# Re-placing seven kinds of side work in a selective-scan tower kernel's slot tables, and TensorE's transposes at a group's start

## The chip, the cores and the metric

The kernel runs on one core of a Trainium2 chip. The metric is the device time of one execution in microseconds. The engines are named as in the profile: PE is TensorE's matmul, PEld its weight load, DVE VectorE, ACT ScalarE, POOL GpSimd, SP SyncE (here only a queue of DMA issues).

## What is computed

A language-model tower of one layer over 8 sequences of 512 tokens: a rank-32 mixture embedding, a Mamba block behind a layer norm, and a dense layer with a routed low-rank part behind another. Cut to what matters here:

```python
h = einsum('c,cbsr,cdr->bsd', probs, take(E_in, x, axis=1), W_out)       # embedding
proj = layernorm(h) @ in_proj_w;  x, z = split(proj)                      # 2048 channels each
xc = silu(conv_b + sum_k conv_w[:, k] * shifted(x, k))
ssm = einsum('bdl,ed->ble', xc, x_proj_w)                                 # dt (64), B (16), C (16), each rms-normed
dt = softplus(dt_r @ dt_proj_w.T + dt_bias)
for n in range(16):                                                       # a scan over time for each state n
    state_n[t] = exp(dt * A[:, n]) * state_n[t-1] + dt * B[n] * xc
ys = sum_n C[n] * state_n
y = (ys + D * xc) * silu(z)
h = h + y @ out_proj_w.T
h = h + layernorm(h) @ W.T + b + (one of four low-rank products, chosen by a softmax gate)
```

## The kernel before

The work goes sequence by sequence; here a sequence is called a batch, and there are 8 (`b` = 0 to 7) and one pass more (`b` = 8) that only finishes the last. The 16 channel tiles of 128 lie in four groups of four (`GT = 4`). A batch has 64 steps: group `g = s // 16`, state `n = s % 16`. A step has four slots, one for each tile of the group, so a batch has 256 slots. In each slot ACT makes `exp(dt * A)` into one of two PSUM banks (`dA_ps`, line 1599), POOL makes `dt * xc * B` into one of six buffers (`dBx`, line 634), and DVE runs the scan of 512 time points over the two into one of nine buffers (`h_sb`, line 1260).

A step later PE turns the four scanned tiles into time-major form, four transposes for each block of 128 time points (`states_transposed`, line 748, into one of two PSUM banks `hT_ps`), and the sum over the states follows as `y_acc += C[n] * hT`: three blocks by DVE (`accumulate`, lines 1080 and 1073), the fourth by ACT (`scale_part`, line 1420) and POOL (line 567). DVE takes the blocks of step s at slots 4s+6, 4s+7 and 4s+8. ACT's exponential of slot k waits for the scan of slot k-2. The scans of a step's first two slots also wait for the transposes of earlier steps, since they overwrite those buffers.

At each group's start (`n` = 0) PE turns the finished `y_acc` back (`y_back`, line 761, two halves of two tiles), DVE adds `D * xc` (`gate`, line 1091, two in each of the last two slots of step n = 1), POOL multiplies by `silu(z)` (line 650), and it is stored. The first transposes of the new group use the same two banks and wait for gates 2 and 3.

Everything else is side work of the batch before (the output projection, residual, second norm, dense layer: `it.behind`) and of the batch after (embedding, norm, x and z projections, convolution: `it.ahead`). Each piece has a slot number in a table at the head of the file; each engine walks the slots 0 to 255 in order and, behind its own scan work of the slot, issues what the tables name. PE's `fill` work for slot k + 2 (`LAG = 2`) is issued behind the transposes of slot k. There is no scheduler: the tables are the order, each engine's queue is strict, and semaphores hold it back where data or a bank is missing. `f_ps`, `m_ps` and `x_ps` are the PSUM banks of the side work; every user of `m_ps` or `x_ps` waits until the one before in the order has been read out.

The pieces that the change touches:
- `Z_SLOT`: PE's product of a z tile (line 900), into `x_ps` or `m_ps`; ACT copies it out six slots on (`z_copied`, lines 1394 and 1396).
- `A_ZS`, `A_ZS_FIRST` (the latter for batch 0): `z_silu`, ACT's Silu of a pair of z tiles with a table load before and one behind (lines 1405, 1406), and the store to DRAM.
- `D_AT`: PE's product for a dt tile of the next group (line 774); ACT makes |x|, exp and ln of it at slots +5, +6, +7 (lines 1329, 1332, 1335), DVE the sum at `V_SUM` (`softplus_sum`, line 1098), which also frees the bank. POOL then multiplies xc by that tile (`delta`, line 556), in steps n = 13 and 15, ahead of the new group's products.
- `V_S`, `V_M`: DVE's statistics of the residual rows (line 1117, two to a call) and their means (line 1125), of row pair 0 or 1 (`tp`) of the batch before.

## Time and profile before

| what | value |
|---|---|
| median of 3 runs | 4560.03 us (4550.03 to 4563.05) |
| profiled execution | 4558.94 us, span 4557.1 us |
| DVE busy | 4008.3 us (88%) |
| PE busy | 3809.6 us (84%) |
| POOL busy | 3482.8 us (76%) |
| ACT busy | 2619.3 us (57%) |
| first scan, last scan start | 161.35 us, 4331.8 us |
| mean granted clock of PE | 0.935 |

The shares are averages over three parts: a lead-in of 161 us, eight batches of scans, and a last part of 225 us in which DVE has little to do. In the batches DVE is busy for 95% of the time. The rows below are from batch 5, which runs from 2803.7 to 3332.6 us; its slot k begins with the k-th scan (line 1260) counted from 0.

### The profile page before, as it was taken

What the parts mean: (1) busy time and instruction counts of PE and PEld (TensorE: products, weight loads), DVE (VectorE), ACT (ScalarE), POOL (GpSimd) and SP (SyncE); (2) the same over time, 40 slices, a digit from 0 to 9 for tenths busy, and PEclk for the clock granted to TensorE, in tenths of its full rate; (3) what the DMA queues carried; (4) which work ended last, traced back from release to release, by engine and by line L of the source; (5) the groups of instructions that cost most, each with busy time, mean ns of one, the idle gap of its engine ahead of it and who ended that gap; (6) DMA issues with size and microseconds to landing.
All of it is one profiled execution on the core that took longest, in us unless ns stands there. A gap on an engine that the chain in (4) does not pass through costs nothing.

```text
span 4557.1 us, 52913 instructions
## 1 busy us (share of the span) xinstructions
PE 3809.6 (84%) x15905; PEld 2160.1 (47%) x15905; DVE 4008.3 (88%) x4832; ACT 2619.3 (57%) x3902; POOL 3482.8 (76%) x2980
## 2 busy tenths in 40 slices
PE   8777668898898888888888988888888888888798
PEld 4444444454444544444444544445444444444444
DVE  2779999999999999999999999999999999999910
ACT  2556656665566665666566655666566656665500
POOL 0677798878897788877898788977898778989800
PEclk9888769999999999999999999999999999999999
DMA  5344235464555445454454545545455544544454
GB/s 174 107 146 138 91 103 170 141 194 135 160 180 159 151 154 171 143 180 140 163 173 147 177 138 165 179 152 165 139 164 158 179 143 147 183 158 157 136 164 145
DMA packets 368174, 702.74 MB, mean 154 GB/s; under 512 B 32289, under 2 KB 138929, under 8 KB 367762
## 3 DMA queue, kind: packets, MB, share of 16 engines
q1 hardware_dynamic: 226160, 434.79, 29.2%
q10 hardware_dynamic: 140194, 260.37, 18.0%
q0 software_dynamic: 1536, 4.20, 0.3%
q8 instruction: 129, 2.11, 0.2%
q14 instruction: 155, 1.27, 0.1%
HBM read 573.13 MB, written 126.10 MB: 153 GB/s over the span
## 4 chain that ended last, share of the span: by engine, by line
DVE 34%; PE 26%; issue 19%; POOL 15%; ACT 4%; DMA 1%; DVEq 1%; ACTq 0%; POOLq 0%; SPq 0%
DVE h_sb L1260 15%; DVE y_acc L1080 11%; POOL dBx L634 10%; PE hT_ps L748 6%; PE f_ps L799 6%; PE f_ps L835 3%; PE m_ps L900 3%; POOL y_acc L567 3%; DVE cz L1143 3%; PE f_ps L730 2%; ACT dA_ps L1599 2%; ACT y_part L1420 1%; PE hT_ps L761 1%; PE f_ps L788 1%; DVE dt_sb L1098 1%
## 5 line engine op out<-in xcount | busy, mean ns | idle before, releaser
L634 POOL TENSOR_TENSOR dBx<-u_sb,b_row 128x512 f32<-128x512 f32 x2048 | 2568.0, 1275 | 451.0 <-DVE h_sb L1260 447.7
L1260 DVE TENSOR_TENSOR_SCAN h_sb<-dA_ps,dBx 128x512 f32<-128x512 f32 x2048 | 2470.6, 1216 | 147.0 <-ACT dA_ps L1599 74.4
L1599 ACT ACTIVATE dA_ps<-dt_sb,a_sb 128x512 f32<-128x512 f32 x2048 | 1405.1, 689 | 985.7 <-DVE h_sb L1260 960.3
L748 PE MATMUL hT_ps<-ident,h_sb 128*128 128x128 f32 x8192 | 1329.6, 290 | 447.3 <-DVE y_acc L1080 398.0
L748 PEld LDWEIGHTS hT_ps<-ident,h_sb 128*128 128x128 f32 x8192 | 997.4, 148 | 1470.6 <-DVE y_acc L1080 595.6
L1080 DVE SCALAR_TENSOR_TENSOR y_acc<-hT_ps,c_now,y_acc 128x512 f32<-128x512 f32 x1472 | 1075.0, 730 | 40.5 <-PE hT_ps L748 39.7
L799 PE MATMUL f_ps<-w_ring,y_ring 128*128 128x512 f32 x2048 | 1050.0, 605 | 0.0
L567 POOL TENSOR_TENSOR y_acc<-y_acc,y_part 128x512 f32<-128x512 f32 x448 | 569.6, 1271 | 186.2 <-ACT y_part L1420 184.9
L835 PE MATMUL f_ps<-w_ring,h2nT 128*128 128x512 f32 x1024 | 549.3, 629 | 25.6 <-DVE res L1132 25.6
L1420 ACT ACTIVATE y_part<-hT_ps,c_now 128x512 f32<-128x512 f32 x448 | 307.2, 686 | 259.9 <-PE hT_ps L748 256.1
L900 PE MATMUL m_ps<-lowT,m_ring 128*128 128x512 f32 x736 | 382.1, 644 | 53.9 <-DVE cz L1146 40.9
L799 PEld LDWEIGHTS f_ps<-w_ring,y_ring 128*128 128x128 f32 x2048 | 325.8, 195 | 61.2 <-issue 61.2
L900 PEld LDWEIGHTS m_ps<-lowT,m_ring 128*128 128x128 f32 x736 | 138.8, 204 | 218.4 <-issue 138.9
L556 POOL TENSOR_TENSOR u_sb<-u_sb,dt_sb 128x512 f32<-128x512 f32 x128 | 160.7, 1271 | 59.2 <-DVE dt_sb L1098 59.2
L835 PEld LDWEIGHTS f_ps<-w_ring,h2nT 128*128 128x128 f32 x1024 | 167.3, 200 | 59.0 <-issue 59.0
L925 PEld LDWEIGHTS x_ps<-wx_sb,cz 128*128 128x128 f32 x960 | 145.8, 197 | 99.0 <-issue 99.0
L650 POOL TENSOR_TENSOR xcg<-xcg,szg 128x512 f32<-128x512 f32 x128 | 160.3, 1275 | 26.6 <-DVE xcg L1091 21.5
L1143 DVE SCALAR_TENSOR_TENSOR cz<-m_ps,cw_sb,cz 128x511 f32<-128x511 f32 x224 | 165.6, 739 | 4.0
L761 PE MATMUL hT_ps<-ident,y_acc 128*128 128x128 f32 x512 | 92.0, 332 | 85.3 <-DVE y_acc L1080 74.3
L1117 DVE BATCH_NORM_STATS2 stats<-res 128x6 f32<-128x512 f32 x64 | 41.0, 686 | 123.0 <-ACT res L1479 123.0
L788 PE MATMUL f_ps<-wout_sb,lowTb 128*128 128x512 f32 x256 | 137.8, 627 | 8.5 <-DVE res L1132 6.1
L925 PE MATMUL x_ps<-wx_sb,cz 128*128 128x96 f32 x960 | 142.1, 274 | 0.0
(171 smaller groups left out, 2833.5 us busy)
## 6 DMA issues: line engine op xcount, KB each, us to landing
b_row<-b_rows ACTq DMA_DIRECT2D x512, 256.0 KB, 3.4
w_ring<-w_o SPq DMA_DIRECT2D x256, 512.0 KB, 4.0
y_ring<-y_spill SPq DMA_DIRECT2D x256, 256.0 KB, 4.5
w_ring<-w_f SPq DMA_DIRECT2D x128, 512.0 KB, 4.1
m_ring<-m_in SPq DMA_DIRECT2D x256, 128.0 KB, 4.1
u_sb<-xc_spill SPq DMA_DIRECT2D x32, 1024.0 KB, 8.1
xcg<-xc_spill SPq DMA_DIRECT2D x32, 1024.0 KB, 8.0
silu_z_spill<-z_st ACTq DMA_DIRECT2D x64, 512.0 KB, 3.2
```

Source lines behind the costliest of these rows:

```text
L567: nc.gpsimd.tensor_tensor(y_acc[:, tb, :], y_acc[:, tb, :], y_part[:, S % 2, :], ALU.add).then_inc(part_added, 1)
L634: nc.gpsimd.tensor_tensor(dBx[:, (4 * S + i) % NX, :], u_sb[:, g % 2, i, :], b_row[:, s % 4, :], ALU.mult) \
L748: mm = nc.tensor.transpose(hT_ps[:, tb % 2, i * P:(i + 1) * P], h_sb[:, (4 * S + i) % NH, tb * P:(tb + 1) * P], ident[:, :])
L799: mm = nc.tensor.matmul(f_ps[:, tb, :], y_ring[:, j, i, tb * P:(tb + 1) * P], w_ring[:, jw, i * L:(i + 1) * L], start=False, stop=(kp == 7 ...
L835: mm = nc.tensor.matmul(f_ps[:, tb, :], h2nT[:, 2 * k + i, tb * P:(tb + 1) * P], w_ring[:, j, i * L:(i + 1) * L], start=(k == 0 and i == 0 ...
L900: mm = nc.tensor.matmul(bank, m_ring[:, j, k * P:(k + 1) * P], lowT[:, batch % 2, :, k, :], start=(k == 0), stop=(k == 1))
L925: mm = nc.tensor.matmul(x_ps[:, tb * E:(tb + 1) * E], pair_at(ba, q)[:, c % 2, tb * P:(tb + 1) * P], wx_sb[:, c, :], start=(c == 0 and tb ...
L1080: nc.vector.scalar_tensor_tensor(out=y_acc[:, tb, :], in0=hT_ps[:, tb % 2, :], scalar=c_now[:, tb, n:n + 1], in1=y_acc[:, tb, :], op0=ALU. ...
L1143: linked(conv_chain, base + j, nc.vector.scalar_tensor_tensor(out=row[:, j:L], in0=bank[:, 0:L - j], scalar=cw_sb[:, c, 3 - j:4 - j], in1= ...
L1260: nc.vector.tensor_tensor_scan(h_sb[:, (4 * S + i) % NH, :], dA_ps[:, i % 2, :], dBx[:, (4 * S + i) % NX, :], 0.0, ALU.mult, ALU.add).then ...
L1420: nc.scalar.activation(y_acc[:, tb, :] if n == 0 else y_part[:, S % 2, :], hT_ps[:, tb % 2, :], ACT.Copy, scale=c_now[:, tb, n:n + 1]).the ...
L1599: nc.scalar.activation(dA_ps[:, i % 2, :], dt_sb[:, g % 2, i, :], ACT.Exp, scale=a_sb[:, 4 * g + i, n:n + 1]).then_inc(exp_done, 1)
```

## The change

It changes slot numbers and one loop of PE's step; no instruction is added or left out.
- z tiles 11, 13, 14, 15 from slots 84, 196, 198, 201 to 86, 192, 199, 202.
- dt tiles of the third group from slots 167, 172, 177, 182 to 167, 171, 175, 179, with ACT's three parts and DVE's sum behind them.
- the dt sums of all groups one slot earlier (`slot + 8` to `slot + 7`), so in the third group from 175, 180, 185, 190 to 174, 178, 182, 186.
- the Silu of the first z pair from slot 3 to 7 (batches 1 to 7), that of the third pair from 67 to 71.
- row statistics: the second row pair's first half from slot 166 to 173, the second halves from 80 and 204 to 81 and 205; the means from 81 and 205 to 83 and 207.
- PE at a group's start: of the side work of four slots, the second slot's piece is issued behind the first two blocks of transposes instead of ahead of them, and the third and fourth each one block later too.

```diff
-Z_SLOT = {46: 4, 51: 5, 58: 6, 65: 7, 72: 8, 75: 9, 79: 10, 84: 11, 187: 12, 196: 13, 198: 14, 201: 15,
+Z_SLOT = {46: 4, 51: 5, 58: 6, 65: 7, 72: 8, 75: 9, 79: 10, 86: 11, 187: 12, 192: 13, 199: 14, 202: 15,
-D_AT = ((32, 35, 38, 41), (90, 95, 100, 105), (167, 172, 177, 182), (206, 211, 217, 222))
+D_AT = ((32, 35, 38, 41), (90, 95, 100, 105), (167, 171, 175, 179), (206, 211, 217, 222))
-A_ZS = {3: 0, 24: 1, 67: 2, 82: 3, 100: 4, 111: 5, 225: 6, 235: 7}
+A_ZS = {7: 0, 24: 1, 71: 2, 82: 3, 100: 4, 111: 5, 225: 6, 235: 7}
-V_S = {4 * h + (42, 80)[half]: (tp, half) for tp, h in HALVES for half in range(2)}
-V_M = {4 * (h + 20) + 1: tp for tp, h in HALVES}
+V_S = {4 * h + (49 if tp else 42, 81)[half]: (tp, half) for tp, h in HALVES for half in range(2)}
+V_M = {4 * (h + 20) + 3: tp for tp, h in HALVES}
-V_SUM = {slot + 8: gi for slot, gi in D_SLOT.items()}
+V_SUM = {slot + 7: gi for slot, gi in D_SLOT.items()}
...
                     for half in range(2):
                         y_back(it, s, half)
-                        fill_at(it, 4 * s + half)
+                        if half == 0:
+                            fill_at(it, 4 * s)
                 for tb in range(TB):
                     if it.scan:
                         states_transposed(it, s, tb)
-                    if not back:
+                    if tb or not back:
                         fill_at(it, 4 * s + tb)
-                    elif tb in (1, 2):
-                        fill_at(it, 4 * s + tb + 1)
```

PE at the start of the third group (slot 128) before. `hT_ps<-ident,y_acc` are the turned-back tiles, `hT_ps<-ident,h_sb` x4 is one block of transposes, `f_ps` a piece of the output projection, `m_ps<-lowT,m_ring` an x tile, `x_ps<-wx_sb,cz` a piece of the dt, B, C projection:

```order
L761 MATMUL hT_ps<-ident,y_acc 128x128 x8
L799 MATMUL f_ps<-w_ring,y_ring 128x512
L761 MATMUL hT_ps<-ident,y_acc 128x128 x8
L799 MATMUL f_ps<-w_ring,y_ring 128x512
L900 MATMUL m_ps<-lowT,m_ring 128x512 x2
L748 MATMUL hT_ps<-ident,h_sb 128x128 x8
L799 MATMUL f_ps<-w_ring,y_ring 128x512
L925 MATMUL x_ps<-wx_sb,cz 128x96 x2
L748 MATMUL hT_ps<-ident,h_sb 128x128 x4
```

And now, the same place:

```order
L761 MATMUL hT_ps<-ident,y_acc 128x128 x8
L799 MATMUL f_ps<-w_ring,y_ring 128x512
L761 MATMUL hT_ps<-ident,y_acc 128x128 x8
L748 MATMUL hT_ps<-ident,h_sb 128x128 x8
L799 MATMUL f_ps<-w_ring,y_ring 128x512
L900 MATMUL m_ps<-lowT,m_ring 128x512 x2
L748 MATMUL hT_ps<-ident,h_sb 128x128 x4
L799 MATMUL f_ps<-w_ring,y_ring 128x512
L925 MATMUL x_ps<-wx_sb,cz 128x96 x2
```

The first two blocks of transposes went ahead of the x tile; the third block still stands behind it.

ACT from slot 2 of a batch before, with the exponentials (`dA_ps<-dt_sb`), the z copies (`z_st<-m_ps`, `z_st<-x_ps`) and the Silu block between its two table loads:

```order
L1599 ACTIVATE dA_ps<-dt_sb,a_sb 128x512
L1396 ACTIVATE z_st<-m_ps 128x512
L1599 ACTIVATE dA_ps<-dt_sb,a_sb 128x512
L1405 ACT_TABLE_LOAD
L1405 ACTIVATE z_st<-z_st 128x1024
L1406 ACT_TABLE_LOAD
L1408 DMA silu_z_spill<-z_st 128x2x512
L1357 DMA b_row<-b_rows 128x512
L1599 ACTIVATE dA_ps<-dt_sb,a_sb 128x512 x2
L1394 ACTIVATE z_st<-x_ps 128x512
L1599 ACTIVATE dA_ps<-dt_sb,a_sb 128x512 x2
```

And now, from the same exponential on (all of the file's later line numbers are one lower):

```order
L1598 ACTIVATE dA_ps<-dt_sb,a_sb 128x512
L1395 ACTIVATE z_st<-m_ps 128x512
L1598 ACTIVATE dA_ps<-dt_sb,a_sb 128x512
L1356 DMA b_row<-b_rows 128x512
L1598 ACTIVATE dA_ps<-dt_sb,a_sb 128x512 x2
L1393 ACTIVATE z_st<-x_ps 128x512
L1598 ACTIVATE dA_ps<-dt_sb,a_sb 128x512 x2
L1404 ACT_TABLE_LOAD
L1404 ACTIVATE z_st<-z_st 128x1024
L1405 ACT_TABLE_LOAD
L1407 DMA silu_z_spill<-z_st 128x2x512
L1356 DMA b_row<-b_rows 128x512
```

The block stands four exponentials later, behind the other z copy of that pair's neighbour, and one `b_row` transfer is issued ahead of it, the next behind it.

DVE from slot 172 before (`h_sb` the scans, `y_acc` the accumulations, `dt_sb` the sum of a dt tile); the two statistics stand at slot 166, out of this piece:

```order
L1260 SCALAR_TENSOR_TENSOR h_sb<-dA_ps,dBx 128x512
L1080 SCALAR_TENSOR_TENSOR y_acc<-hT_ps,c_now,y_acc 128x512
L1260 SCALAR_TENSOR_TENSOR h_sb<-dA_ps,dBx 128x512 x2
L1080 SCALAR_TENSOR_TENSOR y_acc<-hT_ps,c_now,y_acc 128x512
L1260 SCALAR_TENSOR_TENSOR h_sb<-dA_ps,dBx 128x512
L1080 SCALAR_TENSOR_TENSOR y_acc<-hT_ps,c_now,y_acc 128x512
L1098 SCALAR_TENSOR_TENSOR dt_sb<-m_ps,sp_tmp 128x512
L1260 SCALAR_TENSOR_TENSOR h_sb<-dA_ps,dBx 128x512
```

And now from slot 172:

```order
L1259 SCALAR_TENSOR_TENSOR h_sb<-dA_ps,dBx 128x512
L1079 SCALAR_TENSOR_TENSOR y_acc<-hT_ps,c_now,y_acc 128x512
L1259 SCALAR_TENSOR_TENSOR h_sb<-dA_ps,dBx 128x512
L1116 BN_STATS stats<-res 128x6 x2
L1259 SCALAR_TENSOR_TENSOR h_sb<-dA_ps,dBx 128x512
L1079 SCALAR_TENSOR_TENSOR y_acc<-hT_ps,c_now,y_acc 128x512
L1097 SCALAR_TENSOR_TENSOR dt_sb<-m_ps,sp_tmp 128x512
L1259 SCALAR_TENSOR_TENSOR h_sb<-dA_ps,dBx 128x512
```

The statistics came in behind the scan of slot 173, and the sum stands behind the accumulation of slot 174 instead of 175.

## Rows read from the trace of the kernel before

**Rows 1.** Busy time of batch 5: us, each engine's busy (x instructions), clock, DMA

```profile
2803.70:3332.60 528.90, 449.46 (x1945) 256.48 (x1944) 501.98 (x604) 326.95 (x487) 435.35 (x371) 0.95 0.50 160
```

**Rows 2.** Waits of DVE in batch 5: total us, times, longest us

```profile
DVE h_sb L1260 <- ACT dA_ps L1599: 8.1, 7, 2.3
DVE y_acc L1073 <- PE hT_ps L748: 4.6, 4, 3.1
DVE y_acc L1080 <- PE hT_ps L748: 4.0, 3, 3.0
DVE h_sb L1260 <- PE hT_ps L748: 3.6, 6, 1.3
DVE h_sb L1260 <- POOL dBx L634: 2.6, 3, 1.6
DVE xcg L1091 <- PE hT_ps L761: 0.7, 1, 0.7
```

**Rows 3.** Timeline of ACT, slots 3 and 4: start, us, instruction [idle before]

```profile
2807.51 1.28 ACT L1405 ACT_TABLE_LOAD   x1
...
2809.88 1.28 ACT L1406 ACT_TABLE_LOAD   x1
...
2811.17 1.30 ACT L1599 ACTIVATE dA_ps<-dt_sb,a_sb 128x512 f32<-128x512 f32 x2
```

**Rows 4.** Timeline of DVE, the scans of slots 4, 8, 68 and 72

```profile
2811.90 1.22 DVE L1260 TENSOR_TENSOR_SCAN h_sb<-dA_ps,dBx 128x512 f32<-128x512 f32 x1 [1.66 <-ACT dA_ps L1599]
...
2824.38 1.21 DVE L1260 TENSOR_TENSOR_SCAN h_sb<-dA_ps,dBx 128x512 f32<-128x512 f32 x1
...
2930.02 1.23 DVE L1260 TENSOR_TENSOR_SCAN h_sb<-dA_ps,dBx 128x512 f32<-128x512 f32 x1 [1.22 <-ACT dA_ps L1599]
...
2940.00 1.21 DVE L1260 TENSOR_TENSOR_SCAN h_sb<-dA_ps,dBx 128x512 f32<-128x512 f32 x1
```

**Rows 5.** Timeline of ACT, the z copy of slot 71

```profile
2933.68 0.58 ACT L1394 ACTIVATE z_st<-x_ps 128x512 f32<-128x512 f32 x1
```

**Rows 6.** Timeline of DVE, statistics of slot 166 and the waits of 175 to 178

```profile
3151.46 1.28 DVE L1117 BATCH_NORM_STATS2 stats<-res 128x6 f32<-128x512 f32 x2
...
3170.16 1.22 DVE L1260 TENSOR_TENSOR_SCAN h_sb<-dA_ps,dBx 128x512 f32<-128x512 f32 x1 [2.34 <-ACT dA_ps L1599]
...
3175.74 2.49 DVE L1260 TENSOR_TENSOR_SCAN h_sb<-dA_ps,dBx 128x512 f32<-128x512 f32 x2 [1.34 <-PE hT_ps L748]
3178.96 0.75 DVE L1080 SCALAR_TENSOR_TENSOR y_acc<-hT_ps,c_now,y_acc 128x512 f32<-128x512 f32 x1 [0.73 <-PE hT_ps L748]
```

**Rows 7.** Timeline of PE, the second dt product of the third group

```profile
3172.68 2.08 PE L774 MATMUL m_ps<-dtB,dtw_sb 65*128 65x512 f32 x2 [2.87 <-DVE dt_sb L1098]
```

**Rows 8.** Busy time around that product, columns as in rows 1

```profile
3171.90:3178.70 6.80, 6.02 (x16) 3.85 (x17) 4.95 (x6) 3.80 (x8) 4.33 (x4) 0.50 0.07 11
```

**Rows 9.** Timeline of POOL, the multiplication by the fourth dt tile

```profile
3204.16 1.26 POOL L556 TENSOR_TENSOR u_sb<-u_sb,dt_sb 128x512 f32<-128x512 f32 x1 [2.17 <-DVE dt_sb L1098]
```

**Rows 10.** Timeline of DVE, the scans of slots 192 and 195

```profile
3206.75 1.22 DVE L1260 TENSOR_TENSOR_SCAN h_sb<-dA_ps,dBx 128x512 f32<-128x512 f32 x1 [0.89 <-ACT dA_ps L1599]
...
3213.09 1.22 DVE L1260 TENSOR_TENSOR_SCAN h_sb<-dA_ps,dBx 128x512 f32<-128x512 f32 x1 [1.58 <-POOL dBx L634]
```

**Rows 11.** Timeline of DVE, behind the gates of groups 2 and 3

```profile
3081.77 1.41 DVE L1073 TENSOR_SCALAR y_acc<-hT_ps,c_now 128x512 f32<-128x512 f32 x2 [3.14 <-PE hT_ps L748]
...
3085.73 1.22 DVE L1260 TENSOR_TENSOR_SCAN h_sb<-dA_ps,dBx 128x512 f32<-128x512 f32 x1 [0.78 <-POOL dBx L634]
...
3228.39 0.75 DVE L1073 TENSOR_SCALAR y_acc<-hT_ps,c_now 128x512 f32<-128x512 f32 x1 [0.91 <-PE hT_ps L748]
3229.78 2.51 DVE L1260 TENSOR_TENSOR_SCAN h_sb<-dA_ps,dBx 128x512 f32<-128x512 f32 x2 [0.64 <-PE hT_ps L748]
```

**Rows 12.** Timeline of PE, x tile 7 and z tile 13 in those places

```profile
3079.06 2.23 PE L900 MATMUL m_ps<-lowT,m_ring 128*128 128x512 f32 x4
...
3226.03 1.88 PE L900 MATMUL m_ps<-lowT,m_ring 128*128 128x512 f32 x4
```

More of the change, by code:

```diff
@@ L64 @@
 A_OUT = {4 * (h + 32): tp for tp, h in HALVES}
-A_ZS = {3: 0, 24: 1, 67: 2, 82: 3, 100: 4, 111: 5, 225: 6, 235: 7}
-A_ZS_FIRST = {58: 0, 67: 1, 76: 2, 84: 3, 100: 4, 111: 5, 225: 6, 235: 7}
+A_ZS = {7: 0, 24: 1, 71: 2, 82: 3, 100: 4, 111: 5, 225: 6, 235: 7}
+A_ZS_FIRST = {58: 0, 71: 1, 76: 2, 84: 3, 100: 4, 111: 5, 225: 6, 235: 7}
 A_TAP = {4 * (27 + c) + 1: c for c in range(16)}
```

## The prediction

> **What bounds the kernel now.** I read the busy time by stretch first. One batch takes 528.9 us and VectorE (DVE) works 502.0 us of it, ScalarE (ACT) 327 us, GpSimd (POOL) 435 us, TensorE (PE) 449 us [rows 1]: DVE sets the pace, and what a re-ordering can win is DVE's idle time. The waits of DVE in that batch, next, show how little and where: 23.6 us in 24 waits, of which 8.1 for ACT's exponentials, 12.9 for PE and 2.6 for POOL [rows 2]. I number DVE's scans within a batch 0 to 255 and call each a slot (four slots a step, sixteen steps a group); the code's tables use the same numbers. Then I went to each wait in the timeline and asked what ran on the engine that DVE waited for. I follow batch 5 throughout; the waits stand at the same slots, nearly the same to the hundredth, in the other steady batches (1 to 7), some of them in batch 0 too.
>
> **The change part by part.** All are moves; no engine gets an instruction more or less, so DVE's 502 us stay and the sum is made of waits alone.
>
> *Silu of the first z pair, slot 3 to 7 (batches 1 to 7).* The block is table load, Silu, table load: from 2807.51 to the exponential at 2811.17, 3.66 us [rows 3]. It stands ahead of the exponential of slot 4, and DVE waits 1.66 us there [rows 4]. In slots 6 and 7 DVE has two gates each, then a copy and two accumulations, so the scan of slot 8 starts only at 2824.38 [rows 4]. After the move the block begins when the exponential of slot 7 is over (2815.62) and ends at 2819.28; two exponentials of 0.69 bring 2820.7, 3.7 us before DVE asks. Gain 1.66 a batch, 7 times: 11.6 us. The b_row transfer issued behind the block serves products three steps on and stays covered.
>
> *Silu of pair 2, slot 67 to 71 (all eight).* The same wait is 1.22 us at slot 68 [rows 4]. After the z copy at 2933.68 (0.58) [rows 5] the block would end at 2937.9 and the exponential of slot 72 at 2938.6; the scan of slot 72 starts at 2940.00 [rows 4]. 1.4 us of cover, all of it shifted together. Gain 1.22 x 8 = 9.8 us.
>
> Here a rule speaks against the change. In the rows the exponential starts 0.01 us behind the second load (2809.88 + 1.28 = 2811.16) [rows 3], so a switch costs the load alone. The Trainium skill, "ScalarE: Activation LUTs", section "What ACT_TABLE_LOAD costs", puts a drain of about 1.38 us beside the 1.28 us of each load. By it the block would last 6.4 us, too long by 1.4 us for slot 71, and this part would lose some 11 us of its gain; an estimate from that page, and the trace disagrees with it.
>
> *Row statistics, slot 166 to 173; dt tile sums one slot earlier.* At slot 174 ACT runs the convolution's Silu, then the Ln of dt tile 0, then the exponential of slot 175; DVE waits 2.34 us [rows 6]. DVE did the two statistics (1.28 us) at 3151.46, ahead of that [rows 6]. Taken from there, everything up to ACT's Silu comes about 1.3 us earlier, and the statistics fill DVE's hole in slot 173 instead; slot 174 also takes the sum (0.68) that stood in slot 175. The hole of 2.34 shrinks to about 0.4: 1.95 us.
>
> *dt tiles at 167, 171, 175, 179 in place of 167, 172, 177, 182.* PE's second dt product waits for the first sum, with transposes behind it: 2.87 us idle, then at half clock 2.08 us, and DVE waits 1.34 and 0.73 us at slots 177 and 178 [rows 6, 7]. The granted clock is 0.50, that is 1.2 GHz, in 3171.90:3178.70 [rows 8]. The product now stands one block of transposes earlier and its sum ends earlier, but PE still idles: about 2.4 us by my reckoning. If the clock stays at 2.4 GHz, the transposes are there when DVE asks and 2.1 us go. If it falls to 1.2 GHz as now, transposes 170, 171 and the products between them take until about 3175.9 and nothing of this place is won, not even the 1.95 above. Per batch 0.2 to 4.0; 2.4 us of idleness is nearer to the 2.87 that ended at half clock than to none, so I take 2.1. Seven batches: 15 us, bounds 2 and 28.
>
> *The last dt sum, slot 190 to 186.* POOL idles 2.17 us before its multiplication by that dt tile (3204.16) [rows 9], and behind it stand the products of slots 192 to 195 and two additions. DVE waits 0.89 at slot 192 (the row names ACT, whose exponential was long done; the product ended 0.1 us before) and 1.58 at slot 195 [rows 10]. With the sum four slots (about 10 us) earlier POOL never waits, and its queue reaches slot 195 with its product about when DVE does. Gain 2.47 less 0.3 left, eight times: 17 us (bounds 8 and 20). The price: the third sum now stands behind the squares in slot 182, and PE's last dt product waits some 1.6 us for it with transposes 178 queued behind; DVE wants these two scans later. Nothing at full clock, up to 1.9 at half.
>
> *z tiles 13, 14, 15 to slots 192, 199, 202, and PE's first transposes of a group ahead of the second filler.* At the start of group 3 z tile 13 (3226.03, 1.88 us) stood before the transposes that DVE wanted at slot 200 [rows 12]: 0.91 us, and 0.64 at slot 201 [rows 11]. Slots 198 and 199 wait too, 0.68 for the turned-back tiles and about 0.4 for the transposes, the gate's wait and a rest of the 4.6 us in [rows 2]: 2.6 in all. At slot 192 PE has idle time for it, until slot 195's accumulation. I leave 0.5: 2.1 x 8 = 17 us. At the start of group 2 x tile 7 (3079.06, 2.23 us) and its partner stood before the two transposes that DVE waited 3.14 us for [rows 11, 12]. They now go ahead of it, but the x tile then delays transposes 130 and 131, for which scan 137 waited 0.78 us at 3085.73 already (the row names POOL, which had this product ready long before) [rows 11]: of 3.9 us I count 1.1 won, being one filler of 1.3 us (x_ps and f_ps products) less the 0.7 us PE now waits for gates, plus what half clock cost. Six batches: 6 us, bounds -12 (clock half through it) and +20. At groups 0 and 1 the wait is 0.15 or none: nothing.
>
> *Row statistics 80/204 to 81/205, means one half step later, z tile 11 to 86.* They stand inside the same holes (slots 83 to 85, where most of the 4.0 us in [rows 2] lie: PE behind ACT's Silu at 82, which does not move): nothing, 0 to +-0.3 a batch. On SP's queue the load of z tile 13 goes ahead of two weight and y loads, all issued some four loads ahead of use: nothing.
>
> Sum: 11.6 + 9.8 + 15 + 17 + 17 + 6 = 76 us. The profiled execution took 4558.9 us (span 4557.1), 1 us under the median 4560.0; 4560 - 76 = 4484.
>
> **The rivals.** (1) *PE eats its part.* The places that hang on transposes (dt tiles, group 2, part of group 3) give nothing, since a new PE wait takes the place of the old; what ACT and POOL held back still goes: 11.6 + 9.8 + 17 and 5 of group 3 = 43 us, 4517. For it: half-clock stretches follow PE's idle times [rows 7, 8], and the change gives PE new waits. Against it: shorter waits of DVE also shorten PE's. (2) *Slower by the clock.* PE now waits at each group start for gates 2 and 3 and for the dt sums of slots 174 and 182. At half clock each 512-wide product takes about 1 us more (half of the 2.08 us that the dt product takes there [rows 7]), and PE has about one in each slot; a stretch of 6.8 us as in [rows 8] covers four slots and costs DVE about 3 us. With four such stretches more in each of 8 batches, 96 us are lost against the 76: 4580. It decides from some three more a batch. (3) *The gain is taken back about fully*, two to three stretches more: about 4555. (4) *The longer switch* of the page above, worked out with rows as a block that overruns slot 72 by 1.4 us in eight batches: 4495. (5) *The change does not do what it says*: the order of instructions moves as written, so only waits that hide each other could cancel it; this is in (3).
>
> **How the numbers follow.** Forecast 4484, chance 0.63 (its own range 4462 to 4503); rival 1 0.20; rival 2 0.06; rival 3 0.09; rival 4 0.02. About 0.3% (14 us) is what a measurement of this kernel can tell from no change. All but rival 2 and most of rival 3 lie over that faster: faster 0.87, same 0.07, slower 0.06. The range takes in the upper bounds of the unknown costs and rival 1: 4456 to 4520.
>
> **What would show it.** Right, if scans 4, 68 and 195 follow without a gap and POOL's multiplication before slot 192 does not wait; if the hole at slot 175 is under 0.7 us; if DVE's waits a batch fall from 24 to about 14 us. The dt step is wrong if PE's second dt product again takes 2.08 us and scan 177 waits more than 1 us. The group step is wrong if the wait moves from the two transposes to slot 136 or 137 in full. The whole is wrong if PE's mean clock in a batch falls below the 0.95 it has now.

## The result, and the profile after

The changed kernel takes 4537.35 us (median of 11 runs, 4522.31 to 4545.9), the kernel before 4560.27 (4550.03 to 4564.15): a ratio of 0.9954, 95% interval 0.9944 to 0.9963. It is 23 us faster, and 53 us over the forecast of 4484. The profiled execution has a span of 4535.6 us against 4557.1.

Busy times first (the page's first part, changed kernel), since the forecast held that they stay:

```profile
PE 3837.0 (85%) x15905; PEld 2186.1 (48%) x15905; DVE 4014.5 (89%) x4832; ACT 2621.8 (58%) x3902; POOL 3487.6 (77%) x2980
```

PE is 27 us busier with the same 15905 matmuls, DVE 6 us. The same matmuls took longer, and the mean granted clock fell from 0.935 to 0.926, so the next view is the busy time by batch (columns as in [rows 1]; batch 1, then batch 5, which answers to [rows 1]):

```profile
694.70:1211.00 516.30, 443.70 (x1945) 252.34 (x1944) 500.00 (x604) 327.21 (x487) 436.32 (x371) 0.97 0.50 163
2788.30:3314.00 525.70, 456.84 (x1945) 262.69 (x1944) 500.85 (x605) 327.18 (x487) 436.15 (x371) 0.94 0.50 161
```

The two batches run the same side work and scans, and differ by 9.4 us. Batches 2, 3, 4 and 6 take 525.7, 525.6, 526.0 and 525.6; batch 1 alone is short, and it is also the one with the higher clock and 13 us less of PE's busy time. Before, batches 1 to 6 took 525.3 to 530.9; what else moves a batch's time stands further down, at DVE's work.

DVE's waits in these two batches (total us, times, longest), the largest groups; batch 1:

```profile
DVE y_acc L1072 <- PE hT_ps L748: 3.8, 4, 2.9
DVE y_acc L1079 <- PE hT_ps L748: 3.4, 2, 2.8
DVE h_sb L1259 <- PE hT_ps L748: 2.9, 6, 1.1
DVE h_sb L1259 <- ACT dA_ps L1598: 2.1, 3, 1.2
```

and batch 5:

```profile
DVE h_sb L1259 <- PE hT_ps L748: 11.3, 11, 2.7
DVE y_acc L1079 <- PE hT_ps L748: 5.2, 7, 1.8
DVE y_acc L1072 <- PE hT_ps L748: 1.9, 4, 0.9
DVE h_sb L1259 <- ACT dA_ps L1598: 1.8, 2, 1.2
```

Against [rows 2] ACT's part fell from 8.1 to 2.7 in batch 1 and 2.4 in batch 5 (each with 0.6 before the third group's first sum), POOL's from 2.6 to 0.2 in both. In batch 5 PE's part rose from 12.9 to 18.8 (with 0.4 for the turned-back tiles) and ate it; in batch 1 it fell to 10.1. DVE's idle time by stretch of slots, added up from the timelines (slots 146 to 173, 0.4 in each, are left out):

| slots | before, batch 5 | won by the forecast | after, batch 1 | after, batch 5 |
|---|---|---|---|---|
| 0 to 66 | 2.7 | 1.7 | 1.0 | 1.5 |
| 67 to 82 | 2.1 | 1.2 | 0.9 | 0.9 |
| 83 to 92 | 4.4 | 0 | 4.3 | 4.8 |
| 93 to 134 | 1.5 | 0 | 1.3 | 3.2 |
| 135 to 145 | 4.1 | 1.1 | 4.9 | 2.8 |
| 174 to 189 | 4.6 | 2.1 | 0.9 | 5.2 |
| 190 to 205 | 5.4 | 4.3 | 0.7 | 2.0 |
| 206 to 255 | 1.6 | 0 | 2.0 | 4.1 |
| whole batch | 26.9 | 10.4 | 16.3 | 24.8 |

Batch 1 won 10.6 us, about the forecast's sum for a batch. Batches 2 to 6 idle eight to nine us longer than batch 1 (24.8 to 25.3), at slots 93 to 134, 174 to 205 and 206 to 255, where DVE waits for PE.

**The dt tiles show how.** In both batches PE waits the same 2.46 us for the first sum. PE from there in batch 5:

```profile
3150.34 2.08 PE L774 MATMUL m_ps<-dtB,dtw_sb 65*128 65x512 f32 x2 [2.46 <-DVE dt_sb L1097]
3152.21 1.06 PE L748 MATMUL hT_ps<-ident,h_sb 128*128 128x128 f32 x4
3153.06 1.91 PE L799 MATMUL f_ps<-w_ring,y_ring 128*128 128x512 f32 x2
3154.77 1.01 PE L925 MATMUL x_ps<-wx_sb,cz 128*128 128x96 f32 x4
3155.57 1.06 PE L748 MATMUL hT_ps<-ident,h_sb 128*128 128x128 f32 x4
```

and in batch 1:

```profile
1055.81 1.13 PE L774 MATMUL m_ps<-dtB,dtw_sb 65*128 65x512 f32 x2 [2.46 <-DVE dt_sb L1097]
1056.77 0.60 PE L748 MATMUL hT_ps<-ident,h_sb 128*128 128x128 f32 x4
1057.21 1.02 PE L799 MATMUL f_ps<-w_ring,y_ring 128*128 128x512 f32 x2
1058.07 0.58 PE L925 MATMUL x_ps<-wx_sb,cz 128*128 128x96 f32 x4
1058.49 0.60 PE L748 MATMUL hT_ps<-ident,h_sb 128*128 128x128 f32 x4
```

From the dt product's start to that of the second block of transposes it is 5.2 us or 2.7. The granted clock of the two places, and of slots 100 to 104 in batch 5 and batch 1 (columns as in [rows 1]; the clock is the number after the five busy times):

```profile
3150.20:3157.00 6.80, 6.66 (x17) 4.25 (x18) 3.97 (x6) 2.55 (x5) 2.89 (x3) 0.50 0.23 54
1055.80:1062.60 6.80, 6.79 (x37) 4.78 (x38) 6.76 (x8) 5.24 (x9) 5.36 (x6) 1.00 0.40 108
2979.60:2986.30 6.70, 5.94 (x16) 3.63 (x17) 6.70 (x8) 3.98 (x7) 6.24 (x5) 0.50 0.11 40
883.80:890.60 6.80, 5.03 (x23) 2.75 (x22) 6.80 (x10) 4.52 (x9) 5.15 (x5) 1.00 0.47 138
```

1.2 GHz in one batch, 2.4 GHz in the other, behind the same wait. DVE in batch 5 (the hole of [rows 6] at slot 175 is 0.58 at the sum now, and scan 177 waits longer than in [rows 6]):

```profile
3149.59 0.69 DVE L1097 SCALAR_TENSOR_TENSOR dt_sb<-m_ps,sp_tmp 128x512 f32<-128x512 f32 x1 [0.58 <-ACT sp_tmp L1334]
...
3156.76 2.49 DVE L1259 TENSOR_TENSOR_SCAN h_sb<-dA_ps,dBx 128x512 f32<-128x512 f32 x2 [2.71 <-PE hT_ps L748]
...
3175.07 2.49 DVE L1259 TENSOR_TENSOR_SCAN h_sb<-dA_ps,dBx 128x512 f32<-128x512 f32 x2 [1.19 <-PE hT_ps L748]
...
3200.07 1.22 DVE L1259 TENSOR_TENSOR_SCAN h_sb<-dA_ps,dBx 128x512 f32<-128x512 f32 x1 [1.67 <-PE hT_ps L748]
```

Slot 185 (1.19) waits behind the fourth dt product, which waited 2.7 us for the sum that stands behind the squares. Slot 197 (1.67) waits for transposes 191, which now stand behind z tile 13:

```profile
3197.62 1.88 PE L900 MATMUL m_ps<-lowT,m_ring 128*128 128x512 f32 x4
3199.33 0.60 PE L748 MATMUL hT_ps<-ident,h_sb 128*128 128x128 f32 x4
```

In batch 1 scan 197 waits 0.32 and scan 185 not at all. Batch 5 has 64.9 us at half clock, batch 1 34.1, batch 5 before 47.8 (added up from the clock records).

**DVE's own work grew in one place.** At slot 190 it normalises the B and C rows (`bc_sq<-bcn,rms`, three products). DVE's groups of instructions, before (line 1212) and after (1211); xcount, then busy us and mean ns of one:

```profile
L1212 DVE TENSOR_TENSOR bc_sq<-bcn,rms 128x256 f32<-128x256 f32 x8 | 3.4, 422 | 2.6 <-POOL rms L588 2.6
L1212 DVE TENSOR_TENSOR bc_sq<-bcn,rms 128x64 f32<-128x64 f32 x16 | 2.9, 223 | 0.0
```

```profile
L1211 DVE TENSOR_TENSOR bc_sq<-bcn,rms 128x64 f32<-128x64 f32 x16 | 9.2, 614 | 0.0
L1211 DVE TENSOR_TENSOR bc_sq<-bcn,rms 128x256 f32<-128x256 f32 x8 | 8.9, 1106 | 2.6 <-POOL rms L588 2.6
```

The products take 18.1 us in place of 6.3. The means mix two sizes: in six of the eight batches the 128x256 product takes 1.33 us and one of the two 128x64 products 1.28, all others 0.42 and 0.21. In the kernel before they ran while POOL idled the 2.17 us of [rows 9]; that idle time is what the early last dt sum removed, and now POOL works through while DVE's three take 2.67 us from 3185.15 on. POOL in batch 5:

```profile
3182.47 3.73 POOL L634 TENSOR_TENSOR dBx<-u_sb,b_row 128x512 f32<-128x512 f32 x3
3186.16 1.45 POOL L567 TENSOR_TENSOR y_acc<-y_acc,y_part 128x512 f32<-128x512 f32 x1
```

DVE's first product ends at 3186.5, 0.3 us behind POOL's third; its second at 3187.7, with POOL's addition (3187.6).

In all, DVE's busy time in the eight batches rose by 6.3 us and not by 11.8. The largest part that went the other way is a product of the routing, also of two SBUF operands (`route<-route,gb_sb`, 128x8, 16 times): 2.7 us in place of 12.9. In the two further executions of the changed kernel below it took 5.7 and 6.7, so this gain is less sure than the loss.

One more instruction of DVE has no fixed time: the copy of the C rows at slot 7 of each batch (`c_now<-bcn`), from SBUF to SBUF. Here it is in two batches of no_loop, a kernel described below:

```profile
1744.53 3.79 DVE L1272 COPY c_now<-bcn 128x64 f32<-128x64 f32 x1
2273.03 0.19 DVE L1272 COPY c_now<-bcn 128x64 f32<-128x64 f32 x1
```

The first ends at 1748.3, as do two products of POOL that began at 1745.8. Over all kernels of this document it takes between 0.19 and 4.5 us. So a batch can be 4 us longer or shorter with the same waits, in the kernel before too (0.28 us in its batch 6, 2.59 in batch 5, 2.72 in batch 1), and a batch's length alone says nothing sure about the clock. Between batches 1 and 5 of the changed kernel DVE's busy time differs by 0.85 us of the 9.4; the rest is waiting.

### The profile page after: what moved, and what is told of

The parts are those of the page before. It is cut to its first block, busy times and chain, and to the rows that moved or that the text cites. A ratio compares the mean times of both kernels' runs of the same rounds, so it can differ in the third digit from the quotient of the medians.

```text
span 4535.6 us, 52913 instructions
## 1 busy us (share of the span) xinstructions
PE 3837.0 (85%) x15905; PEld 2186.1 (48%) x15905; DVE 4014.5 (89%) x4832; ACT 2621.8 (58%) x3902; POOL 3487.6 (77%) x2980
## 4 chain that ended last, share of the span: by engine, by line
DVE 33%; PE 29%; issue 18%; POOL 14%; ACT 4%; DMA 1%; DVEq 1%; ACTq 0%; POOLq 0%; SPq 0%
DVE h_sb L1259 15%; DVE y_acc L1079 10%; POOL dBx L634 10%; PE hT_ps L748 7%; PE f_ps L799 7%; PE f_ps L835 3%; PE m_ps L900 3%; POOL y_acc L567 3%; DVE cz L1142 2%; PE f_ps L730 2%; PE f_ps L788 1%; PE m_ps L774 1%; ACT dA_ps L1598 1%; ACT y_part L1419 1%; DVE xcg L1090 1%
## 5 line engine op out<-in xcount | busy, mean ns | idle before, releaser
L1259 DVE TENSOR_TENSOR_SCAN h_sb<-dA_ps,dBx 128x512 f32<-128x512 f32 x2048 | 2463.7, 1212 | 119.2 <-PE hT_ps L748 78.9
L748 PEld LDWEIGHTS hT_ps<-ident,h_sb 128*128 128x128 f32 x8192 | 1012.4, 150 | 1455.9 <-DVE y_acc L1079 540.0
L748 PE MATMUL hT_ps<-ident,h_sb 128*128 128x128 f32 x8192 | 1344.7, 291 | 433.4 <-DVE y_acc L1079 363.0
L556 POOL TENSOR_TENSOR u_sb<-u_sb,dt_sb 128x512 f32<-128x512 f32 x128 | 160.4, 1275 | 11.8 <-DVE dt_sb L1097 11.8
L1142 DVE SCALAR_TENSOR_TENSOR cz<-m_ps,cw_sb,cz 128x511 f32<-128x511 f32 x224 | 165.3, 738 | 4.0
```

The source lines that it names most:

```text
L748: mm = nc.tensor.transpose(hT_ps[:, tb % 2, i * P:(i + 1) * P], h_sb[:, (4 * S + i) % NH, tb * P:(tb + 1) * P], ident[:, :])
L1142: linked(conv_chain, base + j, nc.vector.scalar_tensor_tensor(out=row[:, j:L], in0=bank[:, 0:L - j], scalar=cw_sb[:, c, 3 - j:4 - j], in1= ...
L1259: nc.vector.tensor_tensor_scan(h_sb[:, (4 * S + i) % NH, :], dA_ps[:, i % 2, :], dBx[:, (4 * S + i) % NX, :], 0.0, ALU.mult, ALU.add).then ...
```

## The experiments

Sixteen runs, each beside the kernel before on the same chip, where that took 4558.8 to 4564.2 us (4560.3 beside the changed kernel). Ratios are against the kernel before, differences in us against the medians of the kernel named; changes are given against the kernel named. "Zero products" are matmuls of a column of zeros that add nothing to `f_ps`:

```diff
+                if it.behind and it.scan and slot in WARM:
+                    for _ in range(WARM[slot]):
+                        nc.tensor.matmul(f_ps[0:1, 0, :], eps_sb[:, 2:3], wout_sb[:, 0, 0:L], start=False, stop=False,
+                                         skip_group_check=True)
```

### Filling PE's waits: warm_after, warm_before, warm_elsewhere

```diff
+WARM = {1: 2, 22: 2, 65: 1, 93: 2, 97: 3, 129: 2, 130: 1, 171: 3, 179: 3, 188: 2, 193: 1, 221: 3}
```

> The changed kernel with 23 more products a batch on PE, each 512 columns against a column of zeros, added to the f_ps sum and so without effect on the result; they stand right ahead of twelve places where PE waits 1 to 3.3 us (before the second and fourth dt product, before the turned-back tiles, before transposes 187 and 220). Theory C (the clock takes the gain back): the changed kernel's batch 1 takes 516.3 us and batches 2 to 6 take 525.6 with the same instructions, since half-clock stretches fall at slots 87-91, 100-104, 175-177, 183 and 192-194 there. With PE's waits filled most of these stretches go, the waits of DVE at slots 91, 105, 177, 185 and 197 go with them, a batch takes about 517, the kernel about 4485. Theory Q (the order of PE's queue makes those waits by itself): they stay as they are and the added products only delay; 4537 to 4560.

Measured 4498.51 us, ratio 0.9862 (0.9845 to 0.9878): 39 us under the changed kernel, with 25 products more a batch (the expectation counts 23). Batches 1 to 6 take 517.5 to 522.2 us. DVE's waits in batch 5, the two largest groups:

```profile
DVE h_sb L1265 <- PE hT_ps L750: 5.3, 8, 1.2
DVE y_acc L1085 <- PE hT_ps L750: 4.5, 5, 2.8
```

In batches 1 to 6 the waits at slots 105, 177 and 185 are gone, that of 197 is 0.3, as in batch 1 of the changed kernel; the one at 91 stayed (1.7 to 2.2, but in batch 5), behind PE's 3.8 us for the row copies at slot 83, which nothing filled. Batch 5, the longest, has the copy at slot 7 at 4.5 us, the five others at 0.8. Half-clock time in batches 2 to 6 is 30.7 to 37.5 us in place of 64.9.

The kernel before with 22 of them (the expectation says 20), at its own waits:

> The kernel before with 20 such zero products a batch, ahead of PE's waits in ten places of its own. Theory C: of its 27 us of DVE's idle time a batch the 1.34 and 0.77 at slots 177 and 178 and about 1 us each at slots 84 and 135 come from half-clock stretches; they go, 3 to 5 us a batch, 4530 to 4540. Theory Q: nothing goes, 4560 or some us more.

Measured 4544.96, 0.9969 (0.9954 to 0.9983), 14 us faster. In batches 1 to 6 slots 177 and 178 wait no more and 135 waits 1.3 us, where most batches had 3.0; a new wait at slot 223, 2.6 us in four of the six batches, stands behind the three products put at slot 218. So the clock cost the kernel before some 4 us a batch at those two places; it cost the changed kernel more.

The same number where PE has no wait:

```diff
+WARM = {13: 2, 32: 2, 56: 1, 99: 2, 90: 3, 145: 2, 147: 1, 151: 3, 155: 3, 195: 2, 157: 1, 241: 3}
```

> The changed kernel with the same 25 zero products a batch, but behind products where PE goes on at once (slots 13, 32, 56, 90, 99, 145 to 157, 195, 241) and not ahead of its long waits. Theory C: the stretches at half clock follow the long waits, so those of slots 100, 175, 183 stay, and the added work delays a little: 4530 to 4550. If more products of any kind, anywhere, were what helped, it comes out near the 4498 of the kernel with the products ahead of the waits.

Measured 4605.35, 1.0104 (1.0075 to 1.0133), 68 us slower than the changed kernel, far outside what I expected. Its batches take 535.3 to 537.1 us at a mean clock of 0.96 or 0.97, higher than the changed kernel's 0.94. Two things follow: the gain of the first run comes from where the products stand, not from their number; and a mean clock says little by itself. DVE waits directly behind the added products (slots 18, 21, 37, 95, 153, 156, 157, 246, between 0.6 and 2.0 us each): 25 products of half a us are 12.8 us of PE work, and a batch became 10 us longer: in these places PE had next to no slack.

### One part alone, one part undone: act_alone, no_act, dt_alone, z_back, no_loop, sum_back

```diff
-A_ZS = {3: 0, 24: 1, 67: 2, 82: 3, 100: 4, 111: 5, 225: 6, 235: 7}
+A_ZS = {7: 0, 24: 1, 71: 2, 82: 3, 100: 4, 111: 5, 225: 6, 235: 7}
```

> The kernel before with the Silu moves alone (slots 3 and 67 to 7 and 71). By the sum of waits 21 us come off, 4539. Theory C: the waits at slots 4 and 68 are gone for certain, but the half-clock stretches land elsewhere in each batch, and the total may be anywhere from 4520 to 4560. Theory Q: 4539 within 3 us.

Measured 4528.52, 0.9926 (0.991 to 0.9943): one of the seven steps alone is faster than all seven. Slots 4 and 68 wait no more in any batch. Batches 1 to 6 take 522.0 to 531.0 us; the longest again has the copy at slot 7 at 3.8 us, the others at 0.8. The idle time of the eight batches fell by 24.6 us for a forecast of 21.4, 22.9 of it at slots 0 to 82, where the forecast put it.

The changed kernel with only this step undone:

> The changed kernel with the Silu blocks back at slots 3 and 67. Their waits, 1.66 and 1.22 us, return: 21 us, 4558. If half-clock stretches decide, anything from 4535 to 4565; the two waits are back in any case.

Measured 4550.75, 0.9986 (0.9973 to 0.9999), 13 us over the changed kernel. Waits of 1.66 and 1.21 us or more are back.

The kernel before with the dt tiles, their sums and the statistics alone:

```diff
-D_AT = ((32, 35, 38, 41), (90, 95, 100, 105), (167, 172, 177, 182), (206, 211, 217, 222))
+D_AT = ((32, 35, 38, 41), (90, 95, 100, 105), (167, 171, 175, 179), (206, 211, 217, 222))
-V_S = {4 * h + (42, 80)[half]: (tp, half) for tp, h in HALVES for half in range(2)}
+V_S = {4 * h + (49 if tp else 42, 80)[half]: (tp, half) for tp, h in HALVES for half in range(2)}
-V_SUM = {slot + 8: gi for slot, gi in D_SLOT.items()}
+V_SUM = {slot + 7: gi for slot, gi in D_SLOT.items()}
```

> The kernel before with the dt tiles at 167, 171, 175, 179, all dt sums one slot earlier, and the statistics of the second row pair at slot 173 alone. By the forecast 15 and 17 us come off, 4528. By the changed kernel's trace (2.71 at slot 177 and 1.19 at 185 in place of 1.34 and 0.77, 0.58 left of the 2.34) the dt tiles give nothing, and the last sum still gives 2.4 us a batch: 19 us, 4541. The half-clock stretches elsewhere can shift either by 10.

Measured 4542.4, 0.9968 (0.9954 to 0.9983), 17 us won in place of the forecast's 32. In its batches 1 and 3 to 5 slots 175 to 178 wait 0.1 us or less, the sum at 174 0.6 and slot 185 1.9; in batches 2 and 6 the stretch at half clock falls on slots 174 to 177 again. The three `bc_sq` products take 19.9 us here as well.

z tiles 11, 13, 14 and 15 back at slots 84, 196, 198 and 201, in the changed kernel:

> The changed kernel with z tiles 11, 13, 14, 15 back at slots 84, 196, 198, 201, PE's new group start kept. Theory Q: z tile 13 ahead of transposes 191 makes the wait of 1.66 us at slot 197, z tile 11 at 86 that of 1.67 at slot 91; both go, 0.9 at slot 200 comes back, 2.4 us a batch in 6 batches, about 4522. Theory C: these products hurt only at half clock; the waits of those two slots go, and stretches land elsewhere, 4515 to 4545, with no relation to the 2.4 us.

Measured 4521.57, 0.991 (0.9894 to 0.9927). The waits at 91 and 197 went in every batch; 1.8 us came at slot 201, and in batches 2, 3, 4 and 6 1.9 more at 136, while 177 and 185 wait for nothing there. The total fits the expectation's first number, the slots don't: it was not those two waits against one of 0.9. The wait at 91 is what z tile 11 at slot 86 brought.

PE's loop at a group's start as before, in the changed kernel:

```diff
-                        if half == 0:
-                            fill_at(it, 4 * s)
+                        fill_at(it, 4 * s + half)
...
-                    if tb or not back:
+                    if not back:
                         fill_at(it, 4 * s + tb)
+                    elif tb in (1, 2):
+                        fill_at(it, 4 * s + tb + 1)
```

> The changed kernel with PE's order at the start of a group as before (second filler ahead of the transposes). By the forecast group 2 loses 1.1 us a batch and part of group 3's 2.1 comes back: 6 to 15 us slower, 4543 to 4552. Rival: at full clock the wait of slot 135 only moved to 136 and 137 (1.33 and 0.85 against 0.7, 2.4 and 1.1), so nothing or a small gain, 4530 to 4540.

Measured 4507.63, 0.9888 (0.9872 to 0.9905): 30 us faster than the changed kernel, against both expectations. At slots 135 to 137 it loses about what the forecast said, 3.6 or 3.8 us in place of 2.6 in five of the batches 1 to 6 (2.1 in batch 4). What it wins is elsewhere: its batches 1 to 6 take between 517.1 and 528.5 us, no two alike, batch 0 521.1 in place of 529.4, and in batches 2, 4, 5 and 6 the pair of waits at 177 and 185 (3.9 us in the changed kernel) is one of 1.9. Its shortest and its longest batch are those of the two copies shown above: 3.6 of their 11.4 us are the copy, 7.5 are waits. Over all eight batches DVE idles 24 us less than in the changed kernel, though 2 us more at slots 135 to 145.

The last dt sum back at slot 190 (its tile at 183 in place of 179), in the changed kernel:

> The changed kernel with the last dt tile of the third group at slot 183 in place of 179, its sum at 190 in place of 186, as in the kernel before. Theory S: with the early sum POOL has no idle time at slot 190, and DVE's normalisation of the B and C rows there (three products, bc_sq<-bcn,rms) takes 2.4 us longer a batch beside POOL's work: 0.61 and 1.11 us each in place of 0.22 and 0.42. With the sum back POOL idles 2.2 us again, the three products take 0.2 and 0.4, the waits of 0.9 and 1.6 at slots 192 and 195 are back, and the two cancel: within 6 us of the changed kernel's 4537. The forecast's own sum has it 17 us slower, 4554.

Measured 4518.48, 0.9911 (0.9894 to 0.9927), 19 us faster than with the early sum. The waits at slots 192 and 195 are back (0.90 and 1.59), and DVE's products are short again (DVE's groups, whole kernel):

```profile
L1211 DVE TENSOR_TENSOR bc_sq<-bcn,rms 128x256 f32<-128x256 f32 x8 | 3.3, 415 | 2.6 <-POOL rms L588 2.6
L1211 DVE TENSOR_TENSOR bc_sq<-bcn,rms 128x64 f32<-128x64 f32 x16 | 2.8, 215 | 0.0
```

Between the two profiled executions the eight batches differ by 19 us: 15.5 are work that DVE no longer has (12 of it in these products), 3.5 are idle time, 11.7 us more at slots 190 to 205 and 15 less in the others. So POOL's idle time at slot 190 is what kept the products short: shown by taking it away (two kernels) and giving it back. The Trainium skill, "SBUF — State Buffer", section "SBUF: two separate sides", says that VectorE and GpSimd share one pair of ports as an exclusive lock, held for a whole instruction, when VectorE's instruction has two SBUF inputs and GpSimd's reads SBUF. The trace agrees: `bcn` and `rms` are both in SBUF, and the first two of the three end 0.3 and 0.1 us behind a POOL instruction (2.67 us for the three in place of 0.69), while scans and accumulations, with one input in PSUM, keep 1.21 and 0.73 us beside POOL.

### The place left alone: zs75_only, warm_zs75, warm_x7

In the table above slots 83 to 92 hold 4.4 us that the change left there: ACT's Silu block at slot 82 holds back the row copies that PE waits for.

```diff
-A_ZS = {7: 0, 24: 1, 71: 2, 82: 3, 100: 4, 111: 5, 225: 6, 235: 7}
+A_ZS = {7: 0, 24: 1, 71: 2, 75: 3, 100: 4, 111: 5, 225: 6, 235: 7}
```

With the zero products:

> The changed kernel with the zero products, and the Silu of the fourth z pair at slot 75 in place of 82. The waits at slots 83 to 85 (1.15, 1.9 and 0.2 us) come from this block, which holds back the copies that PE waits for: they shrink to under 0.5 in all, against 1.2 us new at slot 76 or 77. 4498 less 8 times 1.7: 4485. If the copies wait for PE's transposes of the rows instead, nothing goes at 83 to 85: 4508.

Measured 4464.19, 0.9792 (0.977 to 0.9814), 34 us under the kernel with zero products alone. Without them:

> The changed kernel with the Silu of the fourth z pair at slot 75 in place of 82 and nothing else. In the kernel with zero products this move took 34 us, since PE no longer waits 3.8 us for the row copies and the stretches at half clock behind that wait (slots 82 to 91) went too. If those come from this block alone, 3.2 us a batch at slots 83 to 85 and 1.7 at 91 go against 1.4 new at 76: 28 us, 4510. If the stretches just land elsewhere without the zero products: 4515 to 4530.

Measured 4492.9, 0.9862 (0.9836 to 0.9887), 44 us under the changed kernel, 16 more than its waits add up to, though slot 91 still waits 1.1 or 2.1 us in four of the batches 1 to 6. DVE's waits in batch 5 of warm_zs75, the largest groups, and that batch's busy time:

```profile
DVE h_sb L1265 <- PE hT_ps L750: 2.7, 5, 1.1
DVE h_sb L1265 <- ACT dA_ps L1604: 2.1, 2, 1.4
DVE y_acc L1078 <- PE hT_ps L750: 1.5, 4, 1.1
```

```profile
2750.30:3261.20 510.90, 458.14 (x1995) 252.10 (x1994) 500.00 (x604) 327.25 (x487) 435.13 (x371) 0.99 0.50 165
```

Slots 83 to 92 wait for nothing; 1.4 us is the price at slot 76.

Against the kernel with zero products alone, the x tile of group 2 moved out of the transposes' way, and z tile 11 back at slot 84:

```diff
-X_SLOT = {4 * (25 + c) + 3: c for c in range(16)}
+X_SLOT = {4 * (25 + c) + (5 if c == 7 else 3): c for c in range(16)}
-A_TAP = {4 * (27 + c) + 1: c for c in range(16)}
+A_TAP = {4 * (27 + c) + (3 if c == 7 else 1): c for c in range(16)}
```

> The changed kernel with the 25 zero products ahead of PE's waits, z tile 11 back at slot 84, and x tile 7 at 133 in place of 131, its tap (ACT and DVE) at 139 in place of 137. If z tile 11 at 86 is what delays the transposes of slot 91 (1.85 us in the kernel with zero products, none where z tile 11 stands at 84), that wait goes: 7 times 1.85 is 13 us. If x tile 7 ahead of transposes 130 is what DVE waits 1.9 and 1.1 us for at slots 136 and 137, 2 to 3 us a batch go there, 12 to 18 us. Together 4470. If a half-clock stretch is behind both whatever stands there, the waits only move: 4490 to 4505.

Measured 4491.03, 0.9842 (0.9819 to 0.9864), not to be told from the 0.9862 (0.9845 to 0.9878) of warm_after. The wait at 91 is gone as expected; those of 136 and 137 only moved (0.5, 0.9, 1.4, 0.7 and 0.4 us at slots 137, 138, 140, 141 and 143).

### Is it a pattern: after_again, after_delay

> The changed kernel itself once more. If its batches fall into one pattern from any start, batches 2 to 6 take 525.6 us again with half-clock stretches at slots 87 to 91, 100 to 104, 175 to 177 and 209 to 212. If the pattern is chance of one execution, the batches differ, between 516 and 530.

Measured 4536.89, 0.9936 (0.9914 to 0.9959). Batch 1 took 527.0 us this time, with half-clock stretches at slots 88 to 91, 100 to 102 and 182 to 185; batches 2 to 6 took 525.3 to 526.0 with the same thirteen stretches as in the first trace, but for one that stands at slots 224 to 227 or at 233 to 236, in either trace. Batch 2 here and there:

```profile
1218.20:1743.80 525.60, 456.75 (x1945) 262.71 (x1944) 500.96 (x605) 327.27 (x487) 435.55 (x371) 0.94 0.51 161
```

```profile
1211.00:1736.70 525.70, 456.71 (x1945) 262.50 (x1944) 500.51 (x605) 327.31 (x487) 436.00 (x371) 0.94 0.50 160
```

```diff
+                if it.b == 1 and slot == 13:
+                    for _ in range(3):
+                        nc.scalar.preload_act_table_set(EXP_LN_SET)
```

> The changed kernel with three loads more of the table that is there already, on ACT at slot 13 of batch 1 alone: some 2.5 us later once, nothing else. If PE's clock depends on when PE waits and not on the instructions alone, the stretches of batch 1 behind slot 13 fall in other slots than the 82-84, 97-99, 135-136 of the changed kernel, and batch 1 takes 519 plus or minus up to 9; if the pattern of batches 2 to 6 is one that the kernel falls into, they take 525.6 all the same. If order alone decides, every batch keeps its time and the total is 4540.

Measured 4534.45, 0.9929 (0.9907 to 0.9952). Batch 1 took 523.6, batches 3, 4 and 5 525.7, 525.7 and 525.5. Only batches 3 and 5 have the pattern: batch 4 has 51 us at half clock, with none at slots 87 to 91, 100 to 104 or 174 to 185, and idles 3.4 us less than batch 3, but its copy at slot 7 takes 3.8 us in place of 1.3; that it is as long is a coincidence. Batches 2 and 6 took 529.1 and 529.2 with a third set, alike to each other. The short batch 1 of the first trace (516.3) came in neither, so it was luck; the pattern filled batches 2 to 6 in two executions and two batches of the delayed one, a frequent state of this kernel and not its only one.

### All three dear parts undone: best_plain, best_warm

The changed kernel with PE's loop as before, the fourth dt tile at 183, and the Silu at 75; no instruction is added:

> The changed kernel with PE's order at a group's start as before, the last dt tile of the third group at slot 183 (sum at 190), and the Silu of the fourth z pair at 75: the three that took 30, 19 and 45 us off alone. If they add up: 4445. If each mainly broke the changed kernel's pattern of half-clock stretches, what they share is won once: 4480 to 4500.

Measured 4471.01, 0.9798 (0.9779 to 0.9818), 66 us under the changed kernel, in which the three alone were 30, 19 and 44. It beats both kernels. Its batch 5:

```profile
2760.80:3273.60 512.80, 443.31 (x1945) 253.38 (x1944) 498.22 (x604) 327.34 (x487) 434.96 (x371) 0.97 0.51 164
```

> The kernel of the run above with 22 zero products a batch ahead of PE's waits of 1.6 us and more (slots 1, 22, 93, 97, 129, 171, 181, 193, 221). With the stretches gone from slots 97 to 104, 175, 184 and 224, 2 to 4 us a batch go: 15 to 30 us under the kernel without them. If the waits left don't depend on the clock, the same or up to 5 us more.

Measured 4468.15, 0.9797 (0.9775 to 0.9819): the same, though half-clock time fell from between 27 and 48 us a batch to between 10 and 17. The three zero products at slot 181 made a wait of 2.5 us at 186 in four of the batches 1 to 6, and the wait at 135 rose from 1.3 to 3.0 in four. With few stretches left, filling wins nothing.

## Why the prediction was wrong

The sign and the engine were right, the size was not: 23 us for 76, outside the range of 4456 to 4520. In the two profiled executions DVE's idle time in the eight batches fell by 31 us, where the sum had 76; its work there grew by 6 and the lead-in by 4, which leaves the 21.5 between the spans. Step by step, with idle time added up over the eight batches:

- *Silu pairs, 11.6 + 9.8 us.* As forecast: scans 4 and 68 have no gap in any batch, and slots 0 to 66 and 67 to 82 idle 11.6 and 8.3 us less (batch 0 won nothing). The step alone gives some 30 us, 13 when taken off the whole. Scan 72 follows without a gap as well, so the longer switch (rival 4) is out.
- *dt tiles and statistics, 15 us.* **The step that failed most.** "2.4 us of idleness is nearer to the 2.87 that ended at half clock than to none, so I take 2.1": I saw that the rows lean to half clock and still took the middle of 0.2 to 4.0. PE idled 2.46 us, the clock fell in batches 2 to 6, and slots 174 to 189 went from 4.6 to 5.2 us (in batch 1 to 0.9). At five batches that is 2.7 us each, 13 us: 1.7 us were won in all. The lower end of the bound had been worked out, nothing of this place won, and was what came. The wait named as "up to 1.9 at half" at the third sum came too, at slot 185 (1.19 us; 1.9 in other kernels).
- *The last dt sum, 17 us.* The waits went as said (POOL waits no more before slot 192, scans 192 and 195 without a gap). The premise at the head of the sum failed, "DVE's 502 us stay": POOL's idle time had been the room in which DVE's normalisation ran, and 11.8 us of DVE work came with its end (18.1 less 6.3). Taken back alone the step gives 19 us: more DVE work saved than waits brought back.
- *Group 3, 17 us.* "At slot 192 PE has idle time for it": not ahead of transposes 191. It costs 1.67 us at slot 197 at half clock before it, 0.32 without. The stretch 190 to 205 won 3.4 us in batch 5 for a forecast of 4.3 (with the sum), 4.7 in batch 1, and 27.3 in all for 34.
- *Group 2, 6 us.* In size as forecast, 1.3 us in batch 5 for 1.1, though 0.8 lost in batch 1, where the two transposes' wait moved to slot 136 nearly in full (2.9), and in batch 5 the wait split over slots 135 to 137 (0.6, 1.0, 1.1). As an edit it was dear all the same: undone, 30 us are won, though 2 us are lost at slots 135 to 145.
- *Row statistics, z tile 11: "nothing, 0 to +-0.3 a batch".* Missed: slots 83 to 92 lost 0.4 to 1.8 us in every batch, 8 in all. The wait at slot 91 (1.7 us in batches 2 to 6) came with z tile 11 at slot 86 and goes with it (z_back, warm_x7).
- *What no step had.* In batches 2 to 6 slots 93 to 134 lost 1.5 to 1.7 us each and 206 to 255 0.3 to 2.5, together 14 us, with no instruction moved in most of these slots. There the stretches at half clock lie otherwise (slots 100 to 104, 209 to 212 and 233 to 236 in batch 5; before 97 to 99, 220 to 223 and 234 to 236). The second rival had this mechanism and asked for three more stretches a batch with 0.06; there were 17 us more of half clock a batch. I gave it a price for all or nothing, and did not put its smaller form into the likeliest case. The prediction's own signs of a miss came: a dt product of 2.08 us again with over 1 us of waiting at scan 177 (2.71), and a mean clock in a batch under 0.95 (0.94).
- Four us more came in the lead-in, whose instructions are the same: the first scan starts at 165.3 us, before at 161.4. Over all executions profiled it lies between 161.4 and 165.6, for kernels derived from either, so this is no effect of the change.

In sum, rival 1 ("PE eats its part", 4517) named what happened, and what happened went beyond its price, toward rival 3. Open is why batches 2 to 6 mostly fall into one pattern: the runs show that they do, not what selects it. Also open is how much of the 30 us of no_loop, and of the 15 us of idle time that sum_back saved away from its own slots, comes from chance in where the stretches fall: every edit that shifts PE's waits changes them, each of these kernels has one profiled execution, and no run here separates the two.

## What to carry to other kernels

A re-ordering in which every moved wait is counted right can still lose most of its sum to PE's clock, since the stretches at half clock behind PE's waits land in other places; compare batches of one trace with the same instructions before costing a wait, by their waits and busy times and not by their length alone. Where a PE wait of 2 to 3 us stands ahead of transposes or products that the pacing engine needs, cost it at half clock, and look first for the longest such wait (here 3.8 us behind one Silu block, 44 us for moving one number), not for the most. And an idle stretch of POOL is no waste when DVE works on two SBUF operands in it (11.8 us here).

## What the runs showed that I had not expected

- The same code at the same slot with the same 2.46 us of PE's idle time ran at 1.2 GHz in one batch and at 2.4 GHz in another of one execution; the batch took 525.7 or 516.3 us.
- Single steps are not additive and can be worth more alone: one of seven gave 30 us, all seven 23.
- DVE's products of two SBUF operands took up to 1.28 us in place of 0.22 (128x64) and 1.33 in place of 0.42 (128x256) once POOL worked beside them; a copy of 128x64 once a batch took 0.19 to 4.5 us.
- Where PE's waits were filled with 25 products a batch the kernel became 39 us faster; the same number in busy places made it 68 us slower, at a higher mean clock.
